# Pairwise products of 24 fields on one core: the number of fields that are loaded a second time, three or two

### What is the reference?

```python
# x: (2048, 24, 128) float32, W: (276, 128, 128) float32
pairs = list(itertools.combinations(range(24), 2))
p = jnp.einsum('bpe,pef->bpf', x[:, pi, :], W) * x[:, pj, :]   # (2048, 276, 128)
```

### What does the change do?

`TWICE` goes from 3 to 2. The diff is one line; the rest follows in `Plan`.

```diff
-TWICE = 3
+TWICE = 2
```

### What did one profiled run look like?

One profiled execution on the slowest core, in us unless ns is written; L12 is line 12 of the kernel. 1 busy time (PEld: TensorE's weight loads), 2 busy tenths in 40 slices (PEclk: granted clock), 3 DMA queues, 4 the chain that ended last, 5 costly groups with the idle time before them and its releaser, 6 DMA issues.

```text
span 806.9 us, 9348 instructions
## 1 busy us (share of the span) xinstructions
PE 768.1 (95%) x3312; PEld 623.2 (77%) x3312; DVE 693.0 (86%) x586; ACT 160.4 (20%) x405; POOL 271.4 (34%) x390
## 2 busy tenths in 40 slices
PE   6999999999999997999999888999999999999994
PEld 4888887888788885888776666888888888888883
DVE  3999999999989876898788767999999899899894
ACT  4322222121221220121122211222112112212200
POOL 6643334234432432232233322333133223223310
PEclk9999999999999998999999999999999999999998
DMA  8999999999999999999999999999999999999998
GB/s 343 428 429 427 428 429 426 427 426 424 422 426 425 425 425 429 423 427 428 428 411 414 418 414 397 405 408 426 425 386 428 427 422 428 429 430 426 405 417 318
DMA packets 46750, 336.43 MB, mean 417 GB/s; under 512 B 5616, under 2 KB 5616, under 8 KB 29808
## 3 DMA queue, kind: packets, MB, share of 16 engines
q1 hardware_dynamic: 33120, 299.65, 88.4%
q10 hardware_dynamic: 11088, 28.84, 9.2%
q0 software_dynamic: 2496, 7.34, 2.3%
HBM read 46.40 MB, written 289.41 MB: 416 GB/s over the span
## 4 chain that ended last, share of the span: by engine, by line
PE 76%; DMA 17%; DVE 4%; issue 1%; POOL 1%; ACT 0%; DVEq 0%
PE prod_ps L332 26%; PE prod_ps L333 25%; PE prod_ps L334 25%; DMA out_dram<-pages 17%; DVE pages L437 3%; DVE x_lo L404 1%; DMA pages<-x_dram 0%; POOL w_lo L273 0%; ACT x_hi L372 0%; POOL x_lo L281 0%; DVE pages L442 0%; DVEq L182 0%; ACT w_hi L359 0%; DVEq L441 0%
## 5 line engine op out<-in xcount | busy, mean ns | idle before, releaser
L437 DVE TENSOR_TENSOR pages<-prod_ps,pages 128x1024 f32<-128x1024 f32 x550 | 651.6, 1218 | 74.6 <-DMA out_dram<-pages 45.0
L332 PE MATMUL prod_ps<-x_hi,w_hi 128*128 128x512 f32 x1104 | 436.4, 395 | 28.1 <-DVE pages L437 12.6
L333 PE MATMUL prod_ps<-x_lo,w_hi 128*128 128x512 f32 x1104 | 433.1, 392 | 0.0
L334 PE MATMUL prod_ps<-x_hi,w_lo 128*128 128x512 f32 x1104 | 432.9, 392 | 0.0
L273 POOL TENSOR_TENSOR w_lo<-w_sb,w_hi 128x128 fp32r<-128x128 f32 x276 | 130.5, 474 | 483.1 <-ACT w_hi L359 483.0
L332 PEld LDWEIGHTS prod_ps<-x_hi,w_hi 128*128 128x128 f32 x1104 | 208.9, 189 | 86.8 <-issue 18.6
L334 PEld LDWEIGHTS prod_ps<-x_hi,w_lo 128*128 128x128 f32 x1104 | 209.2, 190 | 44.2
L333 PEld LDWEIGHTS prod_ps<-x_lo,w_hi 128*128 128x128 f32 x1104 | 209.2, 190 | 41.6
L359 ACT CAST w_hi<-w_sb 128x128 fp32r<-128x128 f32 x276 | 82.0, 299 | 594.4 <-PE prod_ps L334 591.3
L281 POOL TENSOR_TENSOR x_lo<-pages,x_hi 128x512 fp32r<-128x512 f32 x96 | 133.0, 1388 | 28.1 <-ACT x_hi L372 24.8
L372 ACT CAST x_hi<-pages 128x512 fp32r<-128x512 f32 x128 | 79.3, 622 | 27.3 <-PE prod_ps L334 15.1
## 6 DMA issues: line engine op xcount, KB each, us to landing
out_dram<-pages SPq DMA_DIRECT2D x113, 2048.0 KB, 16.8
out_dram<-pages SPq DMA_DIRECT2D x98, 512.0 KB, 11.3
w_sb<-w_dram ACTq DMA_DIRECT2D x66, 256.0 KB, 10.4
pages<-x_dram ACTq DMA_DIRECT2D x11, 1024.0 KB, 11.1
pages<-x_dram SPq DMA_DIRECT2D x8, 1024.0 KB, 15.4
pages<-x_dram POOLq DMA_DIRECT2D x6, 1008.0 KB, 19.3
pages<-x_dram SPq DMA_DIRECT2D x4, 256.0 KB, 4.1
out_dram<-pages SPq DMA_DIRECT2D x4, 256.0 KB, 7.4
```

What stands on the lines that cost most here:

```text
L332: nc.tensor.matmul(prods[:, cols(b)], hi[:], x_hi[g % X_SLOTS][:], start=True, stop=False)
L333: nc.tensor.matmul(prods[:, cols(b)], hi[:], x_lo[g % X_SLOTS][:], start=False, stop=False)
L334: nc.tensor.matmul(prods[:, cols(b)], lo[:], x_hi[g % X_SLOTS][:], start=False, stop=True).then_inc(prod_ready, 1)
L437: nc.vector.tensor_tensor(page[k][:, half], prod_ps[q % 2][:, half], src[:, half], ALU.mult).then_inc(piece_done, 1)
```

### What were the times without the change?

| | |
|---|---|
| profiled execution: its time / its span | 808.79 us / 806.9 us |
| TensorE (PE) matmuls, busy | 768.1 us (95%), 3312 |
| VectorE (DVE) busy | 693.0 us (86%) |
| ScalarE (ACT) / GpSimd (POOL) busy | 160.4 us / 271.4 us |
| bytes moved by DMA | 336.43 MB, mean 417 GB/s; read 46.40 MB, written 289.41 MB |
| stores of 2048 KB (two pieces) | 113, median 16.8 us from issue to landing |
| stores of 512 KB (half a piece) | 98, median 11.3 us |
| VectorE idle before its product line, put down to stores | 45.0 us of 74.6 us |

### Faster or slower?

About level: a run takes 0.22% more time than it did.

The changed kernel takes 811.93 us (median of 20 runs, 808.97 to 813.67) against 810.18 us (median of 20, 808.28 to 811.05): ratio 1.0022, 95% interval 1.0014 to 1.0030. It is slower by 1.8 us, where the forecast was 4.0 us. So 2.1 us of the 3.9 us between the two spans belong to the choice of runs, and single times of the two traces are compared with that in mind.

What follows compares the result with a forecast made beforehand. The prediction took stores (VectorE waiting for pages) to bound the kernel up to the peak of fields and the PE after it: 810.15 - 0.5 + 2.5 + 0.8 + 1.3 = 814.2 us, range 809.5 to 819.5 us.

Steps and rivals of the forecast that it cites:

- Two limits that take turns: Whole kernel: up to about 502 us VectorE waits for pages and so for stores; after the peak the PE sets the pace.
- The removed load counts as nearly nothing, at most 0.5 us: Behind the peak, where the PE sets the pace: dropping a second load of 1.05 MB (2.45 us) gains at most 0.5 us.
- One piece more must have left at the peak, +2.5 us: At the peak: one page fewer takes stores, so one more piece of 1.05 MB must have left, at 415 GB/s, +2.5 us.
- Gaps in the transfers and slow matmuls, +1.3 us: At the peak: gaps between transfers show for about seven pieces and an idling PE falls back to slow matmuls, +1.3 us.
- A half had to land within 4.2 us: At the peak: with two pages a half must land within 5.4 less 1.2 us, 4.2 us; with three it took 6.9 us.
- Eight more pieces as halves, +0.8 us: Some eight more pieces leave as halves, at about 411 instead of 427 GB/s, about +0.8 us.
- The rival named in the prediction: Whole kernel: total bytes limit, held-back stores are made up, 2.45 us come off, 807.7 us; faster by over 0.3% given 0.10.

### Why the forecast of 4.0 us slower came out as 1.8 us

The main cause of the measured slowdown is the wait for pages at the peak of fields, partly paid back by the load that is no longer made. Three single edits of the kernel before give the account, each beside a 95% interval of about 1 us to either side: one page fewer for products at the peak +2.7 us, ten more pieces stored as halves +1.1 us, one second load cut to a sixteenth -1.9 us (-2.7 to -1.1); together 1.9 us, the three edits in one kernel 1.0025, the whole change 1.0022 or 1.8 us.

- **Two limits that take turns: right from about 257 us on.** The prediction had stores pace the kernel up to the peak of fields and TensorE after it. In both traces TensorE issues 178 matmuls in 40 us from 560 to 600 us and 266 in 60 us from 640 to 700 us, and the chain of waits passes through stores until 501.6 us before and 531.5 us after. But its first store stands at 257.1 us before and 257.0 us after, and from 40 to 120 us TensorE was busy for 80.00 of 80 us in the kernel before: up to there TensorE sets the pace too.
- **The removed load counts as nearly nothing, at most 0.5 us: this is the step that failed.** The reason given was that it lies where TensorE sets the pace, and that is true: TensorE was busy without a break from 520 to 796 us in the trace of before, so no product could come sooner. But the kernel ends with its last store and not with its last product. In a stretch where TensorE needs 2.70 us for a piece and the DMA nearly as long (1.11 MB with its weights at 427 GB/s, 2.6 us), a load of 2.45 us pushes the stores behind it back. By these means the slack of 0.1 us a piece would still work all of it off over the 53 pieces behind the load that was cut; the trace shows that it does not, as stores issued from 680 to 700 us landed after 12.7 us and those from 740 to 760 us still after 12.1 us. Why so little is worked off, no run shows. With the load, stores issued from 680 to 760 us landed after 12.5 us (12.0 to 12.2 us in three other traces), without it after 9.7 us, in the changed kernel as in the kernel before with one such load cut. At the end the last stores landed in 7.2 instead of 9.3 us, the drain (from VectorE's last product to the end) was 8.2 to 8.4 instead of 9.9 to 10.4 us, and the cut alone measured -1.9 us, nearly four times the 0.5 us allowed. With a further second load cut in the changed kernel the drain stayed at 8.4 us, and the kernel took 0.5 us less, with an uncertainty of about 1 us: the gain of the first load is not shown to come a second time. The Trainium skill, "DMA: Bandwidth & Descriptors", section "Issuing engines are not separate DMA queues", says that transfers started by different engines run on the same 16 DMA engines and interleave. The traces agree: the load was issued from ScalarE's queue, the stores that land 2.3 to 2.8 us sooner without it from SyncE's.
- **One piece more must have left at the peak, +2.5 us: the wait is there, its size is shown only together with the next term.** A page withheld at the peak alone cost 2.7 us (1.7 to 3.7), the same page withheld 5 to 25 pairs ahead of the peak 0.6 us (-0.2 to 1.3). The DMA lost this time and did not make it up: from 480 to 560 us four traces with two pages at the peak moved 382 to 394 GB/s and four with three pages 394 to 409 GB/s, and with the page withheld stores issued from 680 to 760 us landed after 12.1 us, hardly sooner than the 12.5 us of before.
- **Gaps in the transfers and slow matmuls, +1.3 us: too much.** With the 2.5 us of the piece this made 3.8 us, and the page withheld measured 2.7 us (1.7 to 3.7) for both; no run tells them apart. Gaps are there (DMA share 0.89 over 500 to 520 us with the page withheld, 352 GB/s), but they come with three pages too (0.94 in the trace with the load cut). Slow matmuls were not added: the granted clock, 0.91 over 500 to 520 us in the kernel before, was 1.00 from 500 to 540 us in the changed kernel and 0.83 over 500 to 520 us with three pages and the load cut, so it does not follow the number of pages. A half had to land within 4.2 us, and the median of those issued from 520 to 540 us was 4.2 us, with 3.6 us at the least and 4.8 us at the most; two pages were not quite enough, as TensorE was busy for 18.00 of these 20 us. The Trainium skill, "DMA: Bandwidth & Descriptors", section "Anatomy of one DMA", fits a DMA that GpSimd issues by 2.0 us and the bytes at 436 GB/s, by which a half would be estimated at 3.2 us; the trace has 3.6 us for SyncE's shortest.
- **Eight more pieces as halves, +0.8 us: near.** It was ten, and ten measured 1.1 us (0.2 to 2.0). Counting whole rows of eight pairs misses it by two: at the peak pieces 134 to 177 leave as halves before the change and 130 to 183 after it.

So the cost was forecast at 4.6 us and measured at 3.8 us, the gain at 0.5 us and 1.9 us. The smaller part of the miss (0.8 us, within the uncertainty of its runs) lies in the cost of the peak; the larger (1.4 us, between 0.6 and 2.2 us by the interval of the cut) is the gain left out. The rival named in the prediction was that bytes set the total, so that all of the 2.45 us come off and stores held back at the peak are made up later. It was near on the gain (1.1 to 2.7 us) and wrong about the peak, which cost 2.7 us and was not made up.

### What carries over to other kernels?

Ask of each transfer that is added or removed what is queued behind it at the end, not only whether the engine that sets the pace waits for it: here the DMA share stayed near 1 up to the last stores, and a load in that stretch lengthened the drain by about 2 us. That had an end here: a further load less left the drain at 8.4 us. Read the landing times of stores along the stretch: where they stay level instead of falling back to those of a lone store, the queue keeps what it was given. And price a buffer less at the point where the fewest are left: there a page of 1 MB cost 2.7 us, about one transfer of its size, and earlier little.

### What did the runs show of the hardware?

- A DMA share near 1 is no sign of a full rate: over 500 to 520 us the changed kernel moved 376 GB/s at a share of 1.01, where long stores at the same share moved 427 GB/s (640 to 700 us).
- SyncE needed 1.08 to 1.27 us to issue each of the four last stores of 256 KB, so the last one is issued 3.7 to 3.8 us after the first.
- The same program spreads by 3 to 5 us from run to run (808.28 to 811.05 and 808.97 to 813.67 us), more than the whole effect; only intervals over many runs, and differences within one trace such as the drain (10.4, 10.0, 10.0 and 9.9 us with all loads, 8.2, 8.3, 8.4 and 8.4 us with one fewer or two), could be read at 0.2%.
